# Factors applied per block with accumulating scatters, one closing pass for gates and x, and attention gates spread over bodies

### Which function is being tuned?

```python
mod = (silu(c) @ wmod).reshape(B, 6, 1, -1)           # sa, ca, ga, sb, cb, gb
ga = sign(ga) * maximum(abs(ga), 0.25)                # gb likewise
h = layernorm(x) * (1 + ca) + sa
x = x + ga * attention(h)                             # B 4, S 1024, D 256, 16 heads of 16
h = layernorm(x) * (1 + cb) + sb
logits = h @ gate_w                                   # 8 experts
mult, sel = sparse_mixer_routing(logits)              # two factors and two experts per token
w = sum(mult[:, :, None] * (sel[:, :, None] == arange(E)), axis=1)
y = silu(einsum('th,ehf->etf', h, w1)) * einsum('th,ehf->etf', h, w3)   # F 1024
x = x + gb * einsum('etf,efh,te->th', y, w2, w)
```

### What was edited?

1. Experts: each result row is multiplied by its factor when it leaves PSUM. The factors go to a DRAM array once and are gathered per block (`factors`, two indirect DMAs of one 4-byte element per row). The scatter adds to an array with one row per token (`compute_op=ALU.add`), each block's scatter waits until that of the block before has landed, and rows that only fill a block are out of bounds and left out. The array is set to zero during the attention part.
2. Closing stage: all 8 loads of the sums (512 KB each) are issued first; DVE alone multiplies by the gate and adds x.
3. POOL's order in a body: factors of block i-1, scatter of block i-2, gather of block i+2 (before: gather, then scatter).
4. Attention: the five steps on the modulation rows move from the start into body 0, the gated weights are computed one batch a body in bodies 3 to 6, and the loads of x tiles 5 to 9 are issued ahead of the modulation's transfers.

```diff
@@ attention, SP
             for t in range(5):
                 reload(t)
+            for t in range(5, TPB + 2):
+                reload(t)
             sp.wait_ge(mod_ready, 6)
...
-            for t in range(5, TPB + 2):
-                reload(t)
...
             for w in ALL:
+                if w.b == 1:
+                    sp.wait_ge(zero_set, 1)
+                if 1 <= w.b <= B:
+                    sp.dma_start(sum_dram.rearrange("(b g p) d -> b p g d", b=B, p=P)[w.b - 1], zero[:].rearrange(
+                        "p (a d) -> p a d", a=1).to_broadcast([P, TPB, D])).then_inc(zero_st, 16)
@@ attention, DVE
+            def gates(b, part):
+                if b == 0 and part == 0:
+                    dve.wait_ge(s_modb, 48)
+                    dve.wait_ge(s_late, 48)
+                if part < KD:
+                    nc.vector.tensor_tensor(wog[:, b, part, :], wo[:, part, :], gaB[:, b, :], ALU.mult)
+                else:
+                    nc.vector.tensor_tensor(gob[:, b, :], ob[:], gaB[:, b, :], ALU.mult).then_inc(gates_set, 1)
...
+                if w.b == 0:
+                    mod_gates(0)
+                if 3 <= w.b < B + 3:
+                    gates(w.b - 3, 0)
...
             for w in ALL:
-                if w.b == 2:
-                    gates()
                 body(w)
@@ experts, SP
+            for v in range(2):
+                sp.wait_ge(s_ys[v], 16 * RC * ((BLOCKS + 1 - v) // 2))
+            for g in range(ENDS):
+                sp.dma_start(ya[:, g * END:(g + 1) * END, :], rows(sum_dram)[:, g * END:(g + 1) * END, :]).then_inc(f_sum[g], 16)
             for g in range(ENDS):
                 sp.wait_ge(f_x, g + 1)
                 sp.dma_start(out_v[:, g * END:(g + 1) * END, :], X1[:, g * END:(g + 1) * END, :]).then_inc(s_out, 16)
-                if g + YB < ENDS:
-                    load(g + YB)
@@ experts, ACT, out_rows
                 act.wait_ge(m_y_ps, b + 3)
+                act.wait_ge(s_mr[v], 16 * RC * (b // 2) + 16 * RC)
...
-                nc.scalar.activation(yr[:, v, :, :], psY[v][:], ACT.Copy, scale=1.0 / WS).then_inc(m_y, 1)
+                for r in range(RC):
+                    ins = nc.scalar.activation(yr[:, v, r, :], psY[v][:, r, :], ACT.Copy, scale=mrow[:, v, r:r + 1])
+                ins.then_inc(m_y, 1)
@@ experts, POOL
+            def factors(v, b):
+                pool.wait_ge(l_of, b + 1)
+                if reused(b, 2):
+                    pool.wait_ge(m_y, b + 1)
+                pool.wait_ge(gate_mr, b + 1)
+                nc.gpsimd.tensor_tensor(gate[:, 2 + v:3 + v], cnt[:, 0:1], cnt[:, 0:1], ALU.add).then_inc(gate_mr, 1)
+                for r in range(RC):
+                    nc.gpsimd.indirect_dma_start(mrow[:, v, r:r + 1], None, mult_dram,
+                                                 bass.IndirectOffsetOnAxis(ap=of[:, v, r:r + 1], axis=0)).then_inc(s_mr[v], 16)
...
             def scatter(v, b):
                 pool.wait_ge(l_go, b + 1)
                 pool.wait_ge(m_y, b + 3)
+                if reused(b, 1):
+                    pool.wait_ge(s_ys[1 - v], 16 * RC * ((b + v) // 2))
...
-                    nc.gpsimd.indirect_dma_start(ys_dram, bass.IndirectOffsetOnAxis(ap=go[:, v, r:r + 1], axis=0),
-                                                 yr[:, v, r, :], None).then_inc(s_ys[v], 16)
+                    nc.gpsimd.indirect_dma_start(sum_dram, bass.IndirectOffsetOnAxis(ap=go[:, v, r:r + 1], axis=0),
+                                                 yr[:, v, r, :], None, bounds_check=B * S - 1, oob_is_err=False,
+                                                 compute_op=ALU.add).then_inc(s_ys[v], 16)
...
             def body(u, i, more):
+                if reused(i, 1):
+                    if isinstance(i, int) and i == 1:
+                        pool.wait_ge(s_mult, 16)
+                    factors(1 - u, i - 1)
+                if reused(i, 2):
+                    scatter(u, i - 2)
                 if ahead(i, 2):
                     gather(u, i + 2)
-                if reused(i, 2):
-                    scatter(u, i - 2)
@@ experts, DVE
+            def of_list(v, b):
+                if reused(b, 2):
+                    dve.wait_ge(s_mr[v], 16 * RC * (b // 2))
+                nc.vector.tensor_copy(of[:, v, :], lists[:, 1, bass.ds(b * RC, RC)]).then_inc(l_of, 1)
...
-            dve.wait_ge(r_mult, 1)
+            dve.wait_ge(s_x1, 16)
             for g in range(ENDS):
...
+                y, x = ya[:, g * END:(g + 1) * END, :], X1[:, g * END:(g + 1) * END, :]
+                dve.wait_ge(f_sum[g], 16)
                 gb = gbB[:, g * END // TPB, :].rearrange("p (a d) -> p a d", a=1).to_broadcast([P, END, D])
-                nc.vector.tensor_tensor(acc, acc, gb, ALU.mult).then_inc(f_gate, 1)
+                nc.vector.tensor_tensor(y, y, gb, ALU.mult).then_inc(f_gate, 1)
+                dve.wait_ge(f_gate, g + 1)
+                nc.vector.tensor_tensor(x, x, y, ALU.add).then_inc(f_x, 1)
```

More of the change, by code:

```diff
@@ L51 @@
 ENDS = NT // END
-YB = 4
 WS = 64.0
@@ L58, in adaln, with attention @@
     mod_dram = nc.dram_tensor("mod_dram", (B, 6 * D), F32, kind="Internal").ap()
+    h2_dram = nc.dram_tensor("h2_dram", (B * S, D), F32, kind="Internal").ap()
     x1_dram = nc.dram_tensor("x1_dram", (B * S, D), F32, kind="Internal").ap()
-    h2_dram = nc.dram_tensor("h2_dram", (B * S, D), F32, kind="Internal").ap()
-    ys_dram = nc.dram_tensor("ys_dram", (2 * B * S + BLOCKS * ROWS, D), F32, kind="Internal").ap()
+    sum_dram = nc.dram_tensor("sum_dram", (B * S, D), F32, kind="Internal").ap()
+    mult_dram = nc.dram_tensor("mult_dram", (2 * B * S, 1), F32, kind="Internal").ap()
     with ExitStack() as whole:
         LG = whole.enter_context(nc.sbuf_tensor("LG", [P, NT, E], F32))
-        attention(nc, x, qkv_wT, qkv_b, out_wT, out_b, cT, wmod, gate_w, ident, ident16, rope, mod_dram, x1_dram, h2_dram, LG)
-        experts(nc, w1, w2, w3, ident, below, counts, mod_dram, x1_dram, h2_dram, ys_dram, LG, out)
-def attention(nc, x, qkv_wT, qkv_b, out_wT, out_b, cT, wmod, gate_w, ident, ident16, rope, mod_dram, x1_dram, h2_dram, LG):
+        attention(nc, x, qkv_wT, qkv_b, out_wT, out_b, cT, wmod, gate_w, ident, ident16, rope, mod_dram, x1_dram, h2_dram, sum_dram, LG)
+        experts(nc, w1, w2, w3, ident, below, counts, mod_dram, x1_dram, h2_dram, sum_dram, mult_dram, LG, out)
+def attention(nc, x, qkv_wT, qkv_b, out_wT, out_b, cT, wmod, gate_w, ident, ident16, rope, mod_dram, x1_dram, h2_dram, sum_dram, LG):
     with ExitStack() as ctx:
@@ L137, in attention @@
         ob = sb("ob", [P, D])
+        zero = sb("zero", [P, D])
         psS = [ctx.enter_context(nc.psum_tensor(f"psS{i}", [P, 2, HALF], F32)) for i in range(2)]
@@ L150, in attention @@
         setup = sem("setup")
+        zero_set = sem("zero_set")
         o_zero = sem("o_zero")
@@ L205, in attention @@
         h2_st = [sem(f"h2_st{u}") for u in range(2)]
+        zero_st = sem("zero_st")
         c_h2T_ps = sem("c_h2T_ps")
@@ L326, in _ @@
                 sp.wait_ge(h2_st[u], 16 * NT // 2)
+            sp.wait_ge(zero_st, 16 * B)
         @block.scalar
@@ L393, in _ @@
             nc.gpsimd.memset(mhalf[:], -0.5).then_inc(setup, 1)
+            nc.gpsimd.memset(zero[:], 0.0).then_inc(zero_set, 1)
             nc.gpsimd.memset(eps[:], LN_EPS).then_inc(setup, 1)
@@ L431, in body @@
                     c = w.add
-                    if c == 0:
-                        pool.wait_ge(gates_set, 1)
+                    if c % TPB == 0:
+                        pool.wait_ge(gates_set, c // TPB + 1)
                     pool.wait_ge(s_xC[c % 2], 16 * (c // 2) + 16)
@@ L483, in mod_rows, with mod_gates @@
                 ins.then_inc(mod_ready, 1)
-                dve.wait_ge(mod_ready, 1)
+            def mod_gates(k):
+                dve.wait_ge(mod_ready, k + 1)
                 m4 = mod.rearrange("b (s d) -> b s d", s=4)
[L486 to L505, removed]
+                if k == 0:
+                    ins = nc.vector.tensor_scalar(sgn, m4[:, 0::3, :], 0.0, 2.0, ALU.is_ge, ALU.mult)
+                elif k == 1:
+                    nc.vector.tensor_scalar(m4[:, CB - GA, :], m4[:, CB - GA, :], 1.0, None, ALU.add)
+                    ins = nc.vector.tensor_scalar(sgn, sgn, -1.0, None, ALU.add)
+                elif k == 3:
+                    ins = nc.vector.tensor_scalar(m4[:, 0::3, :], m4[:, 0::3, :], 0.25, None, ALU.max)
+                else:
+                    ins = nc.vector.tensor_tensor(m4[:, 0::3, :], m4[:, 0::3, :], sgn, ALU.mult)
@@ L507, in variance @@
+                ins.then_inc(mod_ready, 1)
+            def gates(b, part):
[4 more added lines that the diff above has]
+                    nc.vector.tensor_tensor(wog[:, b, part, :], wo[:, part, :], gaB[:, b, :], ALU.mult)
+                else:
+                    nc.vector.tensor_tensor(gob[:, b, :], ob[:], gaB[:, b, :], ALU.mult).then_inc(gates_set, 1)
             def variance(step, i, st, mv, t):
```

(127 more changed lines are left out.)

### What did one profiled run look like?

One profiled execution on the slowest core, in us unless ns is written; L12 is line 12 of the kernel. 1 busy time (PEld: TensorE's weight loads), 2 busy tenths in 40 slices (PEclk: granted clock), 3 DMA queues, 4 the chain that ended last, 5 costly groups with the idle time before them and its releaser, 6 DMA issues. The chain is left out here.

```text
span 1530.9 us, 32046 instructions
## 1 busy us (share of the span) xinstructions
PE 1325.0 (87%) x12328; PEld 882.7 (58%) x12328; DVE 1000.0 (65%) x1776; ACT 989.5 (65%) x1143; POOL 631.4 (41%) x657
## 2 busy tenths in 40 slices
PE   5668999999999999999513999999999999999940
PEld 2423344444444443334313888888888888888830
DVE  5856566666666664222385787777777877877738
ACT  2566887777787778998013667666666666676632
POOL 3644567777777773111324123223222233232124
PEclk9779999999999999999555999999999999999975
DMA  3100000000000000000246456657667566567436
GB/s 109 64 7 8 8 22 22 25 29 29 28 27 29 25 22 22 22 25 23 64 135 220 161 219 235 245 195 248 229 211 252 209 227 253 192 241 238 132 127 223
DMA packets 108950, 183.80 MB, mean 120 GB/s; under 512 B 7732, under 2 KB 82484, under 8 KB 108856
## 3 DMA queue, kind: packets, MB, share of 16 engines
q1 hardware_dynamic: 101368, 162.05, 30.6%
q0 software_dynamic: 7488, 20.46, 4.2%
HBM read 159.66 MB, written 22.82 MB: 119 GB/s over the span
## 5 line engine op out<-in xcount | busy, mean ns | idle before, releaser
L384 ACT ACTIVATE EX<-psS 128x1024 f32<-128x1024 f32 x512 | 502.3, 1025 | 124.7 <-PE psS L763 121.1
L1437 PE MATMUL psG<-xh,wh 128*128 128x256 f16 x1248 | 342.3, 274 | 3.4 <-issue 2.0
L1437 PE MATMUL psG<-xh,wl 128*128 128x256 f16 x1248 | 342.3, 274 | 0.0
L1437 PE MATMUL psG<-xl,wh 128*128 128x256 f16 x1248 | 342.3, 274 | 0.0
L791 PE MATMUL psO<-EX,V 128*17 128x256 f32 x4096 | 273.5, 385 | 0.0
L1318 DVE SCALAR_TENSOR_TENSOR wl<-wf,wh 128x2048 f16<-128x2048 f32 x117 | 266.8, 2281 | 0.0
L1110 ACT ACTIVATE wh<-wf 128x2048 f16<-128x2048 f32 x117 | 223.6, 1912 | 0.0
L1131 ACT ACTIVATE sg<-psG 128x512 f32<-128x512 f32 x156 | 93.2, 597 | 177.2 <-PE psG L1437 177.2
L763 PE MATMUL psS<-QT,KT 64*128 64x512 f16 x1024 | 195.0, 390 | 12.9 <-ACT EX L384 5.9
L1172 POOL TENSOR_TENSOR gate<-cnt 128x1 f32<-128x1 f32 x39 | 9.5, 244 | 408.8 <-DVE come L1359 399.4
L1421 PE MATMUL psY<-wh,hh 128*128 128x256 f16 x624 | 170.9, 274 | 2.3 <-issue 2.3
(11 more groups left out here) (195 smaller groups left out, 1897.2 us busy)
## 6 DMA issues: line engine op xcount, KB each, us to landing
wf<-w SPq DMA_DIRECT2D x117, 1024.0 KB, 8.3
wf<-ys_dram SPq DMA_DIRECT2D x16, 512.0 KB, 5.9
xA<-x SPq DMA_DIRECT2D x32, 128.0 KB, 2.1
xC<-x SPq DMA_DIRECT2D x32, 128.0 KB, 2.3
x_dram<-x SPq DMA_DIRECT2D x32, 128.0 KB, 1.7
h_dram<-h SPq DMA_DIRECT2D x32, 128.0 KB, 1.7
X<-x_dram SPq DMA_DIRECT2D x1, 4096.0 KB, 15.0
y<-X SPq DMA_DIRECT2D x8, 512.0 KB, 3.1
```

The costliest lines, as they stand in the source:

```text
L384: nc.scalar.activation(EX[:, n % EXN, :], psS[n % 2][:].rearrange("p h q -> p (h q)"), ACT.Exp, scale=SCALE).then_inc(b_exp, 1)
L1437: mm = nc.tensor.matmul(psG[p % 2][:, g, n, :], (wh, wl)[a][:, u, n, k * F + f * P:k * F + (f + 1) * P], (xh, xl)[b][:, u, k, :], start=(k ...
```

### What were the times without the change?

| what | value |
|---|---|
| median of 3 runs | 1530.89 us (1527.42 to 1531.92) |
| the profiled execution: its time | 1532.69 us |
| the profiled execution: its span | 1530.9 us |
| mean granted clock of PE | 0.93 |
| PE busy | 1325.0 us (87%) |
| DVE busy | 1000.0 us (65%) |
| ACT busy | 989.5 us (65%) |
| POOL busy | 631.4 us (41%) |
| packets moved | 183.80 MB, mean 120 GB/s |
| software queue of POOL's DMAs | 20.46 MB, 4.2% of the 16 engines' span |

### What happened to the run time?

Change in run time: -2.2%.

The kernel takes 1496.35 us (median of 4 runs, 1495.18 to 1496.8) where the kernel before takes 1530.81 us (median of 4 runs, the three of the table above and one more): ratio 0.9777, 95% interval 0.976 to 0.9794, so 34.5 us less. The profiled execution after has a span of 1494.8 us at a mean granted clock of 0.941 (before 1530.9 us at 0.93).

The account below looks back on a forecast made before the run. The prediction took PE to bound the expert blocks and DVE the closing stage; 1531 us less 21 at the end and 5 in the attention part gave 1505 us, range 1496 to 1517.

Parts of the forecast that it names:

- 21 us at the end: Closing stage: the kernel's end comes near 1510 us instead of 1530.9, so 21 us less.
- 5 us in the attention part: Attention part: 4 us from moving the modulation chain out of the start and 1 us from spreading the gates.
- Bound by DVE, not by DMA: Closing stage before: DVE's 4.9 us on each of eight groups, about 40 us, set the time rather than transfers.
- 12 MB to 8 MB, some 26 us: Closing stage: transfers fall from 12 MB to 8 MB, which at 316 GB/s take some 26 us.
- forecast of 28 us from the first load to the end: Closing stage after: loads, sums and stores end about 28 us after the first load.
- the added 2 to 3 us: Before the closing stage: POOL's last factor issues and later-landing scatters delay the first load from 1479.7 by 2 to 3 us.
- 4 us for the modulation chain in the start: Start: moving the modulation-row chain into the first full body gives back 4 of its 5.8 us on DVE.
- Perhaps 1 us: Attention bodies: spreading the gates of the third body brings perhaps 1 us more.
- In the middle nothing is to be had: Expert blocks: PE is busy for all of 240 us, so added work fits beside it and gains nothing.
- The strongest way to the other side: Expert blocks: gathers last in POOL's queue come 1.5 us late in 39 blocks, costing 58 us, 1563 us; slower 0.08.
- two more issues of 1 us: Expert blocks: POOL gets two more indirect DMA issues a block at about 1 us each, fitting beside PE.

### Why was the prediction right, and which term was wrong?

The prediction was 1505 us (1496 to 1517) from a sum of 21 us at the end and 5 us in the attention part; 1496.35 us came, 0.35 us inside the range. The direction and the main mechanism held, the size of two terms did not: of 34.5 us gained the sum had 26, and it is short by about 3 us at the end and by about 6 us for the gate products, with 0.5 us too much for the modulation chain. That the time still fell inside the range is owed to its width.

The main cause of the 34.5 us is the closing stage: from its first load to the end it took 51.2 us before and 27.0 us after, 24.2 us less (three more traces that leave the changed stage as it is have 26.5 to 26.6 us). Before, DVE spent 3.68 us on scaling and adding the two rows of a token and 1.22 us on the gates for each of 8 groups, while ACT scaled ahead of it and POOL added x behind it. With the factors applied per block and the sums built by the scatters, DVE needs 2.4 us a group. Two runs show that both halves of this were needed. With two more passes of DVE over each group and the bytes of the change the kernel took 1515.65 us, 19.3 more than the change; with DVE's work of the change but each group loaded twice, so that 12.6 MB move as before, it took 1506.94 us, 10.6 more. The two do not add up, since the longer of the two sets the stage: it took 38.0 us with the bytes of before, and 46.7 us with its passes. The other 4.5 us to the 51.2 of before are for the most part ACT's turn ahead of DVE's first group (1.7 us) and POOL's behind its last (2.4 us), which the change took out of the chain. And with the product with the gates left out as well, the kernel took 1494.37 us, only 2.0 less than the change, and its closing stage 26.1 us in place of 27.0: the bytes of the change need as long as its passes.

Step by step:

- "Bound by DVE, not by DMA" was right for the closing stage before, where the DMA engines were busy for 0.77 of the stage at 246 GB/s, and too strong as a reason: had only the passes gone, bytes would have held back 10.6 us of the gain. The step that said what bytes remain (12 MB to 8 MB, some 26 us) was there, and it is what set the forecast of 28 us from the first load to the end.
- 21 us at the end: 24.2 came. The sum took the stage from 51.2 to 28 us, where it came to 27.0, so this accounts for 1 us. The step that failed is the added 2 to 3 us for POOL's extra issues and for scatters that land later, by which the first load was to go out later. From the start of ACT's last copy out of PSUM to the first load it took 5.5 us before (1474.17 to 1479.70) and 7.0 us after (1460.83 to 1467.82): 1.5 us were added, and POOL's idle time until the block before had landed, 1.4 us, is part of it. But the stretch from the first product of the experts to that copy took 1.8 us less (640.8 us before, 639.0 after; why is not shown), so the first load still went out 11.9 us earlier where the first product had come 11.5 us earlier. With the attention part put back whole, the first load went out at 1479.60 us, as before (1479.70): nothing was added on balance.
- 4 us for the modulation chain in the start: with that chain alone put back the kernel took 1499.81 us, so 3.5 us, and its first scores came at 95.74 us in place of 92.6.
- "Perhaps 1 us" for spreading the gates: this is the term that was most mis-sized. With the burst alone put back the kernel took 1503.19 us, so 6.8 us. The prediction gave no reason for 1 us. It took DVE as an engine with room in the bodies (it is 65% busy over the span) and did not ask who waits while the burst holds it for 7.3 us. PE waited 5.5 us for one tile that DVE writes right behind the burst, and it then worked at granted clock 0.50 where it had 1.00, which is the level of 1.2 GHz in place of 2.4. The Trainium skill (TensorE: Matmul & The Clock Gate, part 1, The HAM clock gate) says that the throttled state is the default and that activity releases it; the rows of the burst agree, 1.00 before the rest and 0.50 right after it.
- "In the middle nothing is to be had" held, and nothing is lost: with the attention part put back whole the kernel took 1507.54 us, which leaves 22 to 23 us of gain, that of the closing stage within the noise. The strongest way to the other side, gathers that come late because they stand last in POOL's order, did not happen: PE is busy for 240.00 of 240 us in the blocks. POOL was loaded more than was reckoned: two more issues of 1 us in each of the 15 blocks would have brought its 65 us of 240 to 95, and 150 came, since the accumulating scatters and the gathers behind them took longer as well. It was still idle for over a third of the time.

Had the burst been priced by PE's wait in the trace (5.5 us), the sum would have given about 1500.5 us, 4 us from what came and not 9.

### What carries over to other kernels?

A burst of small work on an engine that has room on average costs as much as the engines that wait behind it, plus the time they need to get back to speed: look at the stretch around it for engines that run dry, not at the share of busy time, and spread it. In a closing stage without matmuls write down two sums, passes and bytes, for the state before and after; the time follows the longer one, with the first load, the last store and the turns of other engines at both ends on top, and taking away from one alone soon uncovers the other. Work that can ride on an instruction that is there anyway (a factor as the scale of the copy out of PSUM, a sum as the scatter's own) cost nothing here, since PE, the engine that is full in the blocks, did not see it (busy for 240.00 of 240 us).

### What did the runs show of the hardware?

- An indirect DMA held POOL for longer once it accumulated and had a bounds check. Alone at the end, a plain scatter of 128 rows of 1 KB kept POOL for 0.98 us, the new one for 1.6 us; gathers of 128 single elements 0.97 us. Which of the two additions costs it was not tried. In the blocks it was 2.0 us (1.6 for the first of a pair, 2.4 for the second), and the plain gathers that follow it rose as well. Spans on POOL are rough, and some of these overlap. POOL in the blocks, before and then after (line, engine, operation, count, busy us, mean ns, idle before):

```profile
L1188 POOL DMA_INDIRECT ys_dram<-yr,go x30 | 32.5, 1082 | 7.3 <-issue 7.3
L1174 POOL DMA_INDIRECT xr<-h_dram,come x28 | 27.2, 971 | 6.4 <-issue 4.4
```

```profile
L1215 POOL DMA_INDIRECT sum_dram<-yr,go x30 | 60.5, 2017 | 7.0 <-issue 7.0
L1191 POOL DMA_INDIRECT xr<-h_dram,come x28 | 51.5, 1838 | 6.5 <-issue 6.5
L1202 POOL DMA_INDIRECT mrow<-mult_dram,of x29 | 27.8, 957 | 6.5 <-issue 4.6
```

- The accumulating scatter lands 0.3 us later than the plain one: 2.73 us after its issue in the last block against 2.41 us.
- The Trainium skill (DMA: Bandwidth & Descriptors, Rules for kernel authors) asks that an accumulating DMA wait for the semaphore of an earlier one on the same bytes, since an addition can otherwise be lost. No run here left that wait out; its price is the 1.4 us wait in the last block and nothing that shows in the blocks before.
- In the closing stage a full DMA share did not mean one rate. In the run that loads each group twice, it was 348 GB/s ahead of the first store's issue, with loads alone, and 385 GB/s once the last load had landed, with stores alone, all of 512 KB and at a share of 1.09:

```profile
1470.00:1483.00 13.00, 0.00 (x0) 0.00 (x0) 9.80 (x8) 0.00 (x0) 0.00 (x0) 0.50 1.09 348
...
1492.50:1501.00 8.50, 0.00 (x0) 0.00 (x0) 2.21 (x2) 0.00 (x0) 0.00 (x0) 0.50 1.09 385
```

- The Trainium skill (HBM Reference, Specifications (TRN2)) gives about 425 GB/s for a core that streams alone; the closing stages did not come to that, and the 385 of the stores is the most that a stretch of 5 us or more has here.
